# A non-local layer and a graph layer on eight images: which layer runs one query group ahead

**Profile.** The page is one execution under the profiler, slowest core; times in us unless marked ns, Lnnn a source line. Parts: engine busy times, 40 slices in busy tenths (PEclk is TensorE's granted clock), DMA queues, the critical chain, the costliest instruction groups (busy, mean ns, idle before and its releaser), DMA issues.

```text
span 5831.7 us, 131827 instructions
## 1 busy us (share of the span) xinstructions
PE 5114.1 (88%) x54528; PEld 3005.2 (52%) x54528; DVE 4677.3 (80%) x8033; ACT 3370.8 (58%) x5057; POOL 3359.9 (58%) x2951
## 2 busy tenths in 40 slices
PE   5777999779997799978999689996999969999799
PEld 2333555436554455644555355563555625555466
DVE  8876888678886798857888688885888858898676
ACT  4554666546665466654666456664566645666455
POOL 3453666646666466664666556664566745667433
PEclk8987999889998899978999799996999969999899
DMA  0000000000000000000000000000000000000000
GB/s 20 8 8 1 5 7 7 9 1 5 7 7 8 2 5 6 9 6 2 5 7 9 6 2 7 7 9 3 2 7 7 9 3 2 3 3 4 2 5 5
DMA packets 17188, 34.26 MB, mean 6 GB/s; under 512 B 3600, under 2 KB 4304, under 8 KB 16592
## 3 DMA queue, kind: packets, MB, share of 16 engines
q1 hardware_dynamic: 16592, 25.85, 1.7%
HBM read 17.45 MB, written 8.39 MB: 4 GB/s over the span
## 4 chain that ended last, share of the span: by engine, by line
PE 59%; DVE 27%; POOL 6%; issue 5%; ACT 2%; SPq 0%; POOLq 0%; DMA 0%; ACTq 0%; DVEq 0%
PE acc_ps L394 15%; DVE max_part L1171 11%; DVE w_rest L1202 7%; PE row_ps L346 7%; PE row_ps L343 6%; PE row_ps L347 6%; PE col_ps L370 6%; PE col_ps L371 6%; PE col_ps L367 4%; POOL w_rest L940 3%; PE acc_ps L398 2%; PE acc_ps L397 2%; DVE neg_max L1176 1%; PE proj_ps L496 1%; DVE max_cols L1192 1%
## 5 line engine op out<-in xcount | busy, mean ns | idle before, releaser
L940 POOL TENSOR_TENSOR w_rest<-w_exp 128x512 f16<-128x512 f32 x2560 | 2953.6, 1165 | 1920.9 <-ACT w_exp L728 1833.0
L1171 DVE TENSOR_REDUCE max_part<-row_ps 128x1 f32<-128x512 f32 x4096 | 2757.4, 685 | 955.9 <-PE row_ps L347 534.8
L728 ACT ACTIVATE w_exp<-col_ps,scales 128x512 f32<-128x512 f32 x2048 | 1408.7, 688 | 1275.0 <-PE col_ps L371 1214.5
L394 PE MATMUL acc_ps<-v,w_exp 128*128 128x65 f16 (+1 forms) x14336 | 1741.5, 209 | 310.2 <-POOL w_rest L940 217.2
L728 ACT ACTIVATE w_exp<-col_ps,scales_now 128x512 f32<-128x512 f32 x2048 | 1406.1, 687 | 786.0 <-PE col_ps L367 782.3
L394 PEld LDWEIGHTS acc_ps<-v,w_exp 128*128 128x128 bf16 x14336 | 1247.9, 100 | 993.1 <-POOL w_rest L940 301.1
L394 PE MATMUL acc_ps<-v,w_rest 128*128 128x65 f16 (+1 forms) x14336 | 1726.4, 208 | 0.0
L394 PEld LDWEIGHTS acc_ps<-v,w_rest 128*128 128x128 f16 x14336 | 1214.8, 100 | 414.7 <-issue 36.5
L1202 DVE TENSOR_TENSOR w_rest<-w_exp 128x512 f16<-128x512 f32 x1536 | 1283.4, 836 | 61.0 <-ACT w_exp L728 61.0
L343 PE MATMUL row_ps<-k,q 96*128 96x512 f16 x2048 | 807.9, 395 | 151.3 <-DVE max_part L1171 131.8
L346 PE MATMUL row_ps<-k1a,q1a 128*128 128x512 f16 x2048 | 827.0, 404 | 105.2 <-DVE max_part L1171 96.0
(11 more groups left out here) (163 smaller groups left out, 4876.5 us busy)
## 6 DMA issues: line engine op xcount, KB each, us to landing
x_sb<-x_dram SPq DMA_DIRECT2D x128, 128.0 KB, 2.8
out_dram<-out_sb SPq DMA_DIRECT2D x64, 128.0 KB, 2.3
w_stat<-wstat_dram SPq DMA_DIRECT2D x1, 192.0 KB, 2.5
w_proj<-weights_dram SPq DMA_DIRECT2D x1, 144.0 KB, 2.7
bank<-bank_dram SPq DMA_DIRECT2D x1, 128.0 KB, 2.1
g_bias<-g_bias_dram SPq DMA_DIRECT2D x1, 64.0 KB, 2.3
ident<-ident_dram SPq DMA_DIRECT2D x1, 64.0 KB, 2.4
w_out<-out_w_dram SPq DMA_DIRECT2D x1, 32.0 KB, 2.1
```

Of the source, the lines that this page charges most:

```text
L394: mm = pe.matmul(at, part, values, start=False, stop=last, skip_group_check=True)
L728: act.activation(w_exp[layer][:, t % PER, :], col_bank_of(layer, t, two_cols(b, layer, g)), ACT.Exp, scale=by).then_inc(exp_ready[layer], 1)
L940: pool.tensor_tensor(w_rest[layer][:, c, :], w_exp[layer][:, c, :], upper(exp_upper[layer], c, 0, GROUP), ALU.subtract)\
L1171: v.tensor_reduce(max_part[layer][:, i, kt:kt + 1], row_bank_of(layer, i, two), AX_X, ALU.max)\
```

**Timings so far.**

| what | before |
| --- | --- |
| median of three runs | 5827.05 us |
| the profiled execution, its time | 5833.52 us |
| its span in the trace | 5831.7 us |
| TensorE matmul busy | 5114.1 us (88%) |
| VectorE busy | 4677.3 us (80%) |
| ScalarE busy | 3370.8 us (58%) |
| GpSimd busy | 3359.9 us (58%) |
| chain that ended last, TensorE / VectorE / GpSimd | 59% / 27% / 6% |

**Reference program.**

```python
# layer 0, non-local: inter = 32, mb is a bank of 32 x 256
g_x, theta_x, phi_x = (conv1x1(x, w, b).reshape(b, inter, -1) for ...)
f = softmax(einsum('bcn,bcm->bnm', theta_x, phi_x), axis=-1)
y = einsum('bnm,bcm->bcn', f, g_x)
f1 = softmax(einsum('bcn,ck->bnk', phi_x, mb) * inter ** -0.5, axis=-1)
y1 = einsum('bnk,ck->bcn', f1, mb)
x = conv1x1(y, W_w, W_b) + x + conv1x1(y1, Wz1_w, Wz1_b)
# layer 1, graph
adj = softmax(einsum('bic,bcj->bij', x.T, x), axis=-1)
out = einsum('bij,bjc->bic', adj, einsum('bnc,cd->bnd', x.T, weight)).T + x
```

**Patch.** Layer 0 of image e = b+1 runs one group ahead of layer 1 of image b instead of one behind: a `pair_slot` holds group `s` of layer 1 and group `s + 1` of layer 0, for s = 0 to 6. `last_slot`, `between` and `first_slot` are gone. In their place stand `graph_last`, where group 7 of layer 1 of b runs alone while the layer 0 operands of image f = b+2 are built, and `graph_fill`, where group 0 of layer 0 of f runs alone while the layer 1 operands of e are built. The partition maximum of an image goes through a TensorE transpose of the broadcast column and one VectorE reduction, in place of GpSimd's. Layer 0's lone group alternates two column banks, and the layer 1 values are projected into `acc_ps[1]` instead of the second column bank. ScalarE copies the graph layer's residual into `out_sb`, where VectorE's last addition then reads it, so that `x1` is free for the next image; the scales have three buffers, and the loads and semaphores follow the new order.

The order of the program in TensorE's stream, and the core of the diff:

```diff
-            for g in range(NG - 1):
-                solo_slot(0, 0, g)
-            last_slot(None, 0)
+            for g in range(NG):
+                solo_slot_0(0, g)
+            graph_last(None, 0, 1)
+            graph_fill(None, 0, 1)
             for b in range(B - 1):
-                between(b, b + 1, False)
-                first_slot(b, b + 1)
-                for s in range(1, NG):
+                for s in range(NG - 1):
                     pair_slot(b, b + 1, s)
-                last_slot(b, b + 1)
-            between(B - 1, None, True)
+                f = b + 2 if b + 2 < B else None
+                graph_last(b, b + 1, f)
+                graph_fill(b, b + 1, f)
             for g in range(NG):
-                solo_slot(1, B - 1, g)
+                solo_slot_1(B - 1, g)
...
         def two_cols(b, layer, g):
-            return b == B - 1 if layer == 1 else b == 0 and g < NG - 1
+            return b == B - 1 if layer == 1 else b == 0 or g == 0
...
-        v1_ps = col_ps[:, 1, :]
+        v1_ps = acc_ps[1]
...
+            def turn_peak(b, turn_seen, seen):
+                pe.wait_ge(turn_seen, seen)
+                pe.wait_ge(peak_ready, b + 1)
+                pe.sem_inc(y_seen, 1)
+                pe.transpose(turn_ps[:, 0:P], peak[:, 0:1].broadcast_to([P, P]), ident[:, :])\
+                    .then_inc(peak_psum_ready, 1)
...
+            def fill0(e, u):
+                kt, c = divmod(u, PER)
+                if c == 0 and kt < NK:
+                    project_image(e, kt)
+                if u >= VALUES0_AT and (u - VALUES0_AT) % PER == 0 and u < VALUES0_AT + NC:
+                    project_values(0, e, (u - VALUES0_AT) // PER)
+                if u >= ROWS0_AT:
+                    rows0(e, u - ROWS0_AT)
...
+            def graph_last(b, e, f):
                 g = NG - 1
+                for u in range(NC + FILL_TAIL):
+                    kt, c = divmod(u, PER)
+                    if b is not None and u < NC - PER:
+                        step(1, b, g, kt, c, False)
+                    elif b is not None and u < NC:
+                        end_step(1, b, g, u - NC + PER, False, None)
...
+                    if f is not None:
+                        fill0(f, u)
...
+            def graph_fill(b, e, f):
+                two_rows = f is None
+                def beside(u):
+                    if u >= ROWS1_AT and u < ROWS1_AT + NC:
+                        rows1(e, u - ROWS1_AT, two_rows)
+                    if u % PER == 3 and u < NC:
+                        project_values(1, e, u // PER)
...
+                for u in range(NC + BC):
+                    kt, c = divmod(u, PER)
+                    if f is not None and u < NC - PER:
+                        step(0, f, 0, kt, c, False)
+                    elif f is not None:
...
+                            end_step(0, f, 0, u - NC + PER, False, ...)
+                    beside(u)
                 for k in range(PER):
...
+                        first_end(1, e, k, two_rows, ...)
...
-            def peak_over_partitions(b):
-                pool.wait_ge(peak_ready, b + 1)
-                pool.sem_inc(peak_seen, 1)
-                pool.partition_all_reduce(peak_all[:, :], peak[:, :], P, RMAX).then_inc(peak_all_ready, 1)
...
+            def peak_of_image(b):
+                v.wait_ge(peak_psum_ready, b + 1)
+                v.tensor_reduce(peak_all[:, :], turn_ps[:, 0:P], AX_X, ALU.max).then_inc(peak_all_ready, 1)
...
-                    v.tensor_tensor(out_sb[:, cols], turn_ps[0:C, :], x1[0:C, cols], ALU.add)\
+                    v.wait_ge(residual_ready, group_no(b, g) + 1)
+                    v.tensor_tensor(out_sb[:, cols], turn_ps[0:C, :], out_sb[:, cols], ALU.add)\
                         .then_inc(yt_free[1], 1)
```

More of the change, by code:

```diff
@@ L307, in _ @@
                 sp.dma_start(dst, src).then_inc(weights_loaded, 16)
-            for g in range(NG - 2):
+            load_next(0, 0)
+            load_next(0, 1)
+            load_next_last(0)
+            for g in range(2, NG - 1):
                 load_next(0, g)
-            load_next_last(0)
-            load_next(0, NG - 2)
-            with sp.Fori(0, B - 2) as b:
+            for b in range(B):
                 for g in range(NG):
-                    store_group(b, g)
+                    if b < B - 2 and g < NG - 1:
+                        load_next(b + 1, g)
+                    if b < B - 2 and g == 1:
+                        load_next_last(b + 1)
                     if g > 0:
[L316 to L326, removed]
+                        store_group(b, g - 1)
+                store_group(b, NG - 1)
             sp.wait_ge(out_stored, (B * NG + 1) * 16)
@@ L545, in keys1_wait, with rows0, rows1 @@
                 pe.sem_inc(y_seen, 1)
[L547 to L551, removed]
+            def rows0(e, r, two_rows=True):
+                kt, i = divmod(r, PER)
+                if i == 0:
+                    keys0_wait(e, kt)
+                if r == 0 and e > 0:
+                    pe.wait_ge(row_free[1], tile0(e - 1, 1, 0) + 2)
+                    pe.wait_ge(row_free[0], tile0(e, 0, 0) + 2)
+                    pe.sem_inc(y_seen, 1)
+                row_tile(e, 0, 0, kt, i, two_rows)
+            def rows1(b, r, two_rows):
+                kt, i = divmod(r, PER)
+                if i == 0:
+                    keys1_wait(b, kt)
+                if r == 0:
+                    pe.wait_ge(row_free[1], tile0(b, 1, 0) + 2)
+                    pe.wait_ge(row_free[0], tile0(b + 1, 0, 0) + (2 if two_rows else T[0] + 2))
+                    pe.sem_inc(y_seen, 1)
+                row_tile(b, 1, 0, kt, i, two_rows)
             def first_end(layer, b, k, two_rows, turn):
@@ L579, in fill_alone @@
             def fill_alone(e):
[L581 to L586, removed]
-                for k in range(PER + BC):
-                    first_end(0, e, k, True, lambda: turn_maxima_0(e, 0))
-            def solo_slot(layer, b, g):
+                turn_peak(e, weights_loaded, WEIGHTS_IN)
@@ L592, in solo_slot, with solo_slot_0 @@
+            def solo_slot_0(b, g):
+                before = group_no(b, g)
                 for kt in range(NK - 1):
                     for c in range(PER):
[L594 removed]
+                        step(0, b, g, kt, c, True)
                         if (kt, c) == (2, 1) and g > 0:
[L596 to L599, removed]
@@ L600, in solo_slot @@
-                        if (kt, c) == (3, 1) and g > 0 and layer == 0:
-                            project_out(b, g - 1)
-                for _, k in SOLO_END[layer]:
-                    if layer == 0:
-                        end_step(0, b, g, k, True, lambda: turn_maxima_0(b, g + 1))
-                    else:
-                        end_step(1, b, g, k, True, lambda: turn_maxima_1(b, g + 1, group_no(b + 1, 0)))
+                            turn_rows(0, b, g - 1, bank_max_ready, before + 1)
@@ new lines, in solo_slot_0 @@
+                        if (kt, c) == (3, 1) and g > 0:
+                            project_out(b, g - 1)
+                        if (kt, c) == (6, 0) and g == NG - 1:
+                            turn_peak(b + 1, yt_free[0], before + 1)
+                for _, k in SOLO_END[0]:
+                    if g > 0:
+                        end_step(0, b, g, k, True, lambda: turn_maxima_0(b, g + 1, yt_free[0], before + 1))
+                    else:
+                        end_step(0, b, g, k, True, lambda: turn_maxima_0(b, g + 1, bank_max_ready, before + 1))
@@ new lines, in solo_slot_1 @@
+            def solo_slot_1(b, g):
+                before = group_no(b, g)
+                for kt in range(NK - 1):
+                    for c in range(PER):
+                        step(1, b, g, kt, c, True)
+                        if (kt, c) == (2, 1) and g > 0:
+                            turn_rows(1, b, g - 1, max_rows_ready[1], before + 1)
+                for _, k in SOLO_END[1]:
+                    if g > 0:
+                        end_step(1, b, g, k, True, lambda: turn_maxima_1(b, g + 1, yt_free[1], before + 1))
+                    else:
+                        end_step(1, b, g, k, True, lambda: turn_maxima_1(b, g + 1, max_rows_ready[1], before + 1))
@@ L608, in pair_slot @@
             def pair_slot(b, e, s):
+                n0, n1 = group_no(e, s), group_no(b, s)
+                last = s == NG - 2 and e + 1 < B
                 for kt in range(NK - 1):
@@ L613, in pair_slot @@
                         step(1, b, s, kt, c, False)
[L614 to L620, removed]
+                        step(0, e, s + 1, kt, c, False)
@@ new lines, in pair_slot @@
+                        if (kt, c) == (1, 3) and s > 0:
+                            turn_rows(1, b, s - 1, bank_max_ready, n0 + 2)
+                        if (kt, c) == (2, 1):
+                            if s > 0:
+                                turn_rows(0, e, s, yt_free[1], n1 + 1)
+                            else:
```

(270 more changed lines are left out.)

387 lines of the change are left out of this document (118 added, 269 removed).

**Predicted.** No engine was taken as full where the change acts; VectorE's filling of 75% sized the lone slots. Terms of -180 (six rounds), -17 (ends) and -14 us (first fill) sum to -211, so 5615 us, 5500 to 5745 in 8 of 10 cases.

**Outcome.** The edit cost 1.6% of the run time.

The changed kernel takes 5922.5 us (four runs, 5916.79 to 5928.82), the kernel before 5829.42 us in the same comparison. The ratio is 1.0157, with a 95% interval of 1.0139 to 1.0175.

The account below looks back on a forecast made before the run.

Parts of the forecast that it names:

- The step that failed first: Three old stretches per round, 186.5 us: VectorE's 117.4 us at 75% filling takes 157; six rounds give -180 us.
- The 49 pair slots stay: Pair slots: each takes 75.5 us with TensorE busy for 73.04 at the full clock, and all 49 remain.
- VectorE's gap of 15.36 us: In `last_slot`: VectorE idle for 15.36 us at once, with GpSimd's maximum over partitions taken as the cause.
- The estimate for the two ends: Program's ends: 300 us of slots fall away, 283 come, -17; the first fill loses a reduction, about -14.
- The way to the other side: `graph_fill` takes 99 us for some 70 row maxima, `graph_last` 95; time near 5870 us. Slower had chance 0.10.

**Why the prediction was wrong.**

The forecast was 5615 us, 3.6% faster; measured were 5922.5 us, 1.6% slower.

**The main cause.** In the slot where the graph layer's last group runs alone, GpSimd's program places the low part of the previous key block's k ahead of the low part of the new block's first exp tile, and ScalarE casts that k only after the second exp tile of the new block. GpSimd idles for 3.5 to 4 us in five of seven such places with a ready tile behind it, TensorE waits for that tile in each of eight blocks, up to 3.6 us and 25.4 us in all, its granted clock in the slot falls to 0.68, and the slot takes 115 us. With nothing changed but the order on GpSimd, the tile first and then q and k, the slot took 76 us and the kernel 5690.31 us, a ratio of 0.9769 to the kernel before, where the changed kernel stands at 1.0157. (That kernel is called the mended one below.) With ScalarE casting k two exp tiles earlier instead, it took 5753.62 us; with both, 5700.81 us.

**The step that failed first.** The prediction took VectorE's work in the three old stretches, 117.4 us, and laid it into two lone slots at VectorE's filling in one of the old ones, 75%. That gives 157 us and 30 us gained per round. VectorE's share was carried over from a slot whose build had another order. In that old slot k came early (GpSimd's wait before it was 0.69 us), and VectorE was full for three quarters of the time; in the new one VectorE works 48.74 of 115 us. A busy share says how full an engine was behind the waits that were there. It doesn't go along when the order of the other engines is new. To find the wait ahead, the reading needed was GpSimd's and ScalarE's sequences side by side over one key block: what each has to finish before the tile that TensorE wants next.

With the order mended, the gain of this term came out as forecast, in part by luck: the part of a round with the lone slots, build and first pair slot takes 153.39 + 89.31 = 242.70 us against 273.09 before, a gain of 30.4 us where 30 were forecast. Both ends of the subtraction were short. The three old stretches, added up from windows as 186.5 us, took 197.6 (273.09 less a pair slot of 75.5), since the window of `last_slot` began late; what replaces them takes 167.2, not 157. VectorE's filling itself was near: in the mended kernel it works 54.00 + 62.58 + 9.40 = 126.0 us in the two lone slots and the transition behind them, which take 164 us, or 77%.

**The step that failed second.** "The 49 pair slots stay" was sized by one pair slot in the middle of a round. The last one of a round was special before: it took 61.76 us, since the graph layer's last group has no next row tiles, of two matmuls each. In the new order the last pair slot lacks the non-local layer's row tiles, of one matmul, and takes 70 to 74 us in the changed kernel; in the mended one it takes 72.3 to 72.8 in six rounds and 67.06 in the seventh. Over the mended kernel's seven rounds that is 70 us more than before, most of the 75 us by which it, at 5690.31 us, misses the forecast of 5615. The lengths are measured; that the row tiles are their cause is argued, and no run shows it alone.

**What held.** That GpSimd's reduction over the partitions stood behind VectorE's gap of 15.36 us in the old lone slot `last_slot` fits GpSimd's timeline of the kernel before, which has 6.12 us of idle time ahead of that instruction and 7.21 behind it, with no engine to wait for:

```profile
1154.24 0.38 POOL L952 PARTITION_ALL_REDUCE peak_all<-peak  x1 [6.12 <-issue]
1161.83 2.04 POOL L940 TENSOR_TENSOR w_rest<-w_exp 128x512 f16<-128x512 f32 x2 [7.21 <-issue]
```

With the transpose and one VectorE reduction of 0.28 us that gap is gone, though no run changed this alone. The estimate for the two ends, 31 us gained (17 and 14), was near: the changed kernel's spans leave about 28 us, and 39 without the 10.6 us by which the last pair slot in that part grew. The idle transitions were not priced apart: 14 us in each round between the lone slots and the first pair slot, which stayed in the mended kernel too.

**The way to the other side** that the prediction named was the wrong slot: it feared 99 us in the slot that builds the graph layer's operands, for its 70 or so row maxima, and that slot took 75 us. It allowed 95 us for the other one, which took 115, named no wait there, and gave slower a chance of 0.10. Its 5870 us is the time before plus six times 7.5 us and leaves out the 31 us gained at the ends; with them it would be near 5840.

**What to carry to other kernels.**

When work is moved beside other work, each engine gets a new sequence, and an engine that takes its work in order holds up a tile that is ready behind an operand that is late. Write down, for one period of the new loop, what each in-order engine has to finish before the operand that the bottleneck takes next, and put late operands behind ready ones; here a line-up changed on a half-idle engine was worth 3.9% of the time. And when stages are paired differently, price the first and the last pair by themselves: one in the middle doesn't stand for them.

**What the runs showed of the hardware.**

In this kernel a short wait cost TensorE more than its length. With GpSimd's order alone changed, the lone graph slot lost 17 us of TensorE's idle time, and the clock gave back another 22: the two column matmuls ahead of one such wait, of 3.59 us, start 0.23 us apart, the 512-column matmuls behind it 0.43 us, and the mean granted clock of the slot was 0.68 with the waits and 0.91 without. The distances belong to the two levels of 2.4 and 1.2 GHz; in the mended kernel they stay at the first one behind the tile:

```profile
1809.25 0.38 PE L338 MATMUL row_ps<-k,q 96*128 96x512 f16 x1
1809.47 0.38 PE L365 MATMUL col_ps<-q1a,k1a 128*128 128x512 f16 x1
```

The Trainium skill, page "TensorE: Matmul & The Clock Gate", section "Wait — 56ns, not 53.3ns?", gives 426.7 ns and 215.7 ns from start to start for 512 columns at these levels; the 0.43 us behind the wait and the 0.22 us of the mended kernel agree.

Two edits that each remove a wait need not be better together: with both orders changed the time was 5700.81 us, with GpSimd's alone 5690.31 us, and the intervals overlap.
